# Layer 0's 1x1 filters of a four-layer convolution kernel: three split products a tap on the full array, or full precision on quarters of it

## The chip, the cores and the metric

One core of a Trainium2 chip. The metric is device time in microseconds (us) of one execution of the whole kernel; the span of the trace is the time from its first to its last instruction.

## The reference, cut to what matters

Four convolution layers on x, 8 samples of 64 channels of 128 x 128 in float32, with group normalisation between them. The change concerns layer 0 (K = 3, C = 64):

```python
x0 = conv2d(x, w0, b0, pad=1)
x1 = conv2d(x0, w1, b1, pad=1, groups=c)
m = jnp.mean(x0, axis=(2, 3))
x2 = jax.lax.conv_general_dilated(m[:, None, :], w2, ...) + b2[None, :, None]
out = x1 + x2[:, 0, :, None, None]
fil = jnp.einsum('oc,bchw->bohw', w3[:, :, 0, 0], out) + b3[None, :, None, None]
filter_x = fil.reshape(b, c, K * K, h, w)
xp = jnp.pad(x0, ((0, 0), (0, 0), (1, 1), (1, 1)))
unfold_x = jnp.stack([xp[:, :, i:i + h, j:j + w] for i in range(3) for j in range(3)], axis=2)
out = jnp.sum(unfold_x * filter_x, axis=2)
out = jnp.where(out >= 0, out, 0.2 * out)
out = conv2d(out, wf, bf, pad=1) + pre
```

So w3 makes, out of each pixel's 64 values, nine filter values a channel, and each multiplies one of the nine neighbours of x0.

## The kernel before

The program runs in stages, one after the other: `layer0_statistics` (reads all of x once, and casts the weights), `layer0_convolutions`, `layer1_analyse` and `layer1_refine` (a spectral layer), and `layers2_and_3`. The change touches the first two.

**Layout of layer 0.** Partitions 0 to 63 (LO) hold the 64 channels of one row of a pair, 64 to 127 (UP) those of the other row. Even row pairs (X0E) and odd pairs (X0O, TO) are kept apart, and a copy across halves by DMA turns one into the other. A tile is SL = 4 row pairs, 4 x 128 = 512 columns; a sample has 16, the stage 128. Weights are laid out block diagonal, 128 x 128: the same 64 x 64 matrix for both halves, and zeros in the other two quarters.

**Precision.** w0, w3 and wf, and what they multiply, are split into a rounded part and the rest, both float32r (`_hi` and `_lo`; XH and XL, YH and YL, TH and TL), and each product is made of three: hi x hi, hi x lo, lo x hi. For w3 and Y: ScalarE casts YH (L474), VectorE subtracts YL (L599), and TensorE issues three matmuls of 512 columns a tap (L544), 27 a tile. The first convolution (w0) and the last (wf) have 6 weight matrices each, 18 matmuls a tile (L513).

**The turn.** `pipeline` (L249) lays the stages of different tiles into one body. Its offsets say which tile each stage works on: on TensorE w0 is 5 tiles ahead, w3 (`main`) at 0, wf 4 behind. Apart from the first and last turns, the body is in a hardware loop with two tiles a round, semaphore values in registers. Engines are tied by semaphores alone:

- TensorE: per tap k three w3 matmuls into bank `p3[k % 3]`, after the product of tap k - 3 (`mult_done`), then some of w0 or wf by the tables FIRST and FINAL.
- VectorE: per tap the product `p3` x neighbour of x0 into PR (L586), then one tap of the depthwise w1 for the tile 2 ahead, in PSUM (L595); also YL, the leaky rectifier `c_te` (L604) and the final sum `c_out` (L610).
- GpSimd: the sum of the nine products (L415, L422, L427), and the low parts TL (L437) and XL (L441).
- ScalarE: normalisation, casts and moves from PSUM. ScalarE's cast `c_xh` (L494) needs the load of x.
- SyncE's queue, in this order a turn: x0 across halves (L382, L383), the rectified tile across halves (L386, L387; it waits for `c_te`), the store (L391), the loads `c_xr` (L396) and `c_x` (L401).

In layers 1 to 3, which stay as they are, three lines of TensorE matter for the prediction. L1793 is layer 3's convolution with plain float32 operands, on the full array. L1073 (`inverse_pairs`) does, for four channels, four matmuls into partitions 0 to 31, 32 to 63, 64 to 95 and 96 to 127, each with other moving data of 128 columns, plain float32:

```python
for n in range(CT):
    for j in range(4):
        last = pe.matmul(psum[F * j:F * j + F, n * W:(n + 1) * W], S[:, :, CT * t + n], basis[:, j, :],
```

L1083 (`inverse_row_halves`) does three products in float32r, each on partitions 0 to 63 and then on 64 to 127, the halves into two different banks.

## Time and profile before

| | |
|---|---|
| median of 3 runs | 3745.77 us (3744.23 to 3752.74) |
| the profiled execution | 3741.1 us |
| its span | 3738.9 us, mean granted clock 0.956 |
| TensorE matmul, busy | 3206.0 us (86%), 23384 instructions |
| TensorE weight loads | 2427.2 us (65%) |
| VectorE | 2845.4 us (76%) |
| ScalarE | 1424.4 us (38%) |
| GpSimd | 2361.5 us (63%) |

How to read it: the stages have different limits, so a share over the whole span says little. In rows of the profile a line is engine, operation, out<-in, shape and count, then busy us, mean ns of one, and the idle time before it with its releaser. `128*64` behind a matmul is the rows and columns of the array in use. Matmuls overlap, so the time from one start to the next is their price, not the duration of one. PEld is the weight load, SPq the queue on SyncE. A plain float32 matmul shows as two records. Tiles are named without their numbers: `c_p` is `p0` and `p3`, `c_pf` the bank of wf, `c_to` TO, `c_te` TE, `w_hi` the rounded weights of w0 and w3.

### The profile page before, as it was taken

The numbers are of one execution on the slowest core, as the hardware profiler recorded it, in microseconds if no ns is written. First come the engines' busy times: TensorE is split into PE (matmuls) and PEld (weight loads), VectorE is DVE, ScalarE is ACT, GpSimd is POOL, SyncE is SP. The second block draws the span as 40 slices with busy tenths as digits, with TensorE's granted clock in tenths as the row PEclk, the third lists the DMA queues.
The fourth block names the chain that finished last, engine by engine and source line by source line (L and its number), as shares of the span: only waits on it lengthen the run. The fifth ranks groups of instructions, "written<-read, shape, count | busy, mean of one in ns | idle before, by whom it ended". The sixth has DMA issues, their size and how long they took to land. (4 is left out here: it accounts for less than half of the span.)

```text
span 3738.9 us, 75174 instructions
## 1 busy us (share of the span) xinstructions
PE 3206.0 (86%) x23384; PEld 2427.2 (65%) x23384; DVE 2845.4 (76%) x4717; ACT 1424.4 (38%) x2349; POOL 2361.5 (63%) x1289
## 2 busy tenths in 40 slices
PE   0079999999999999999999675678755899999997
PEld 0068888888888888888887575566653555555553
DVE  4569999999999999999999564477744666666661
ACT  0033433333433333333333121277603544444442
POOL 0059988988898998888888400145404555655563
PEclk9999999999999999999999976899977999999998
DMA  9723333333333333333333459764582476776668
GB/s 217 167 67 95 89 94 97 89 94 97 90 96 96 89 96 96 89 97 95 89 95 83 155 207 212 170 154 148 121 159 89 98 172 176 184 177 171 169 146 191
DMA packets 600136, 478.11 MB, mean 128 GB/s; under 512 B 104656, under 2 KB 516112, under 8 KB 595088
## 3 DMA queue, kind: packets, MB, share of 16 engines
q1 hardware_dynamic: 549728, 437.97, 48.4%
q10 hardware_dynamic: 50224, 37.50, 3.4%
q8 instruction: 138, 2.26, 0.3%
q14 instruction: 46, 0.38, 0.0%
HBM read 258.28 MB, written 71.30 MB: 88 GB/s over the span
## 5 line engine op out<-in xcount | busy, mean ns | idle before, releaser
L415 POOL TENSOR_TENSOR c_pr<-c_pr 128x1024 f32<-128x1024 f32 x384 | 960.8, 2502 | 31.3 <-DVE c_pr L586 11.8
L586 DVE SCALAR_TENSOR_TENSOR c_pr<-c_p,b3p,c_x0o 128x512 f32<-128x512 f32 x640 | 476.5, 746 | 82.0 <-PE c_p L544 73.4
L595 DVE SCALAR_TENSOR_TENSOR c_py<-c_x0o,c_w,c_py 128x512 f32<-128x512 f32 x640 | 477.5, 746 | 24.0 <-ACT c_py L461 23.7
L544 PE MATMUL c_p<-c_yh,w_hi 128*128 128x512 f32 x1152 | 456.9, 397 | 7.5 <-DVE c_pr L586 6.3
L544 PE MATMUL c_p<-c_yl,w_hi 128*128 128x512 f32 x1152 | 455.6, 396 | 0.0
L544 PE MATMUL c_p<-c_yh,w_lo 128*128 128x512 f32 x1152 | 454.6, 395 | 0.0
L1793 PE MATMUL s_pc<-s_gw,s_b 128*128 128x512 f32 x960 | 431.3, 600 | 13.4 <-DMA s_gw<-s_g 11.1
L1291 POOL TENSOR_TENSOR r_out<-r_x,r_out 128x1024 f32<-128x1024 f32 x64 | 153.8, 2403 | 447.5 <-DVE r_out L1360 441.3
L441 POOL TENSOR_TENSOR c_xl<-c_x,c_xh 128x650 fp32r<-128x650 f32 x128 | 217.5, 1699 | 272.3 <-ACT c_xh L494 271.8
L470 ACT ACTIVATE c_th<-c_to 128x650 fp32r (+1 forms) x128 | 95.9, 749 | 642.9 <-PE c_pf L513 564.8
L1793 PEld LDWEIGHTS s_pc<-s_gw,s_b 128*128 128x128 f32 x960 | 176.8, 190 | 231.1 <-issue 214.1
L1734 POOL TENSOR_TENSOR s_x<-s_x,s_ob 128x512 f32<-128x512 f32 x128 | 195.8, 1557 | 204.9 <-DMA s_ob<-s_ow 204.8
L513 PE MATMUL c_p<-c_xh,w_hi 128*128 128x512 f32 x768 | 306.5, 399 | 15.1 <-POOL c_xl L441 12.4
L513 PE MATMUL c_pf<-c_th,wf_hi 128*128 128x512 f32 x768 | 306.3, 399 | 9.1 <-DVE c_out L610 9.1
L513 PE MATMUL c_p<-c_xl,w_hi 128*128 128x512 f32 x768 | 306.1, 399 | 0.0
L513 PE MATMUL c_pf<-c_th,wf_lo 128*128 128x512 f32 x768 | 305.8, 398 | 0.0
L513 PE MATMUL c_pf<-c_tl,wf_hi 128*128 128x512 f32 x768 | 305.6, 398 | 0.0
L513 PE MATMUL c_p<-c_xh,w_lo 128*128 128x512 f32 x768 | 305.4, 398 | 0.0
L586 DVE SCALAR_TENSOR_TENSOR c_pr<-c_p,b3p,c_x0e 128x512 f32<-128x512 f32 x384 | 286.4, 746 | 8.7 <-PE c_p L544 0.5
L595 DVE SCALAR_TENSOR_TENSOR c_py<-c_x0e,c_w,c_py 128x512 f32<-128x512 f32 x384 | 286.9, 747 | 0.2
L483 ACT ACTIVATE c_x<-c_x,gn 128x640 f32<-128x640 f32 x128 | 118.4, 925 | 432.3 <-DMA c_x<-in_x_rows_dram 432.2
L544 PEld LDWEIGHTS c_p<-c_yh,w_hi 128*128 128x128 f32 x1152 | 217.3, 189 | 70.7 <-DVE c_pr L586 11.9
(221 smaller groups left out, 6886.9 us busy)
## 6 DMA issues: line engine op xcount, KB each, us to landing
s_gw<-s_g SPq DMA_DIRECT2D x160, 272.0 KB, 5.3
c_x<-in_x_rows_dram SPq DMA_DIRECT2D x256, 160.0 KB, 3.2
c_x0o<-c_x0e SPq DMA_DIRECT2D x256, 130.0 KB, 2.4
st_x<-in_x_dram SPq DMA_DIRECT2D x64, 512.0 KB, 15.8
c_to<-c_te SPq DMA_DIRECT2D x256, 128.0 KB, 2.5
c_xr<-in_x_dram SPq DMA_DIRECT2D x256, 128.0 KB, 2.9
x<-c_out SPq DMA_DIRECT2D x256, 128.0 KB, 2.5
a_x<-x SPq DMA_DIRECT2D x64, 512.0 KB, 7.6
```

What stands on the lines that cost most here:

```text
L415: pool.tensor_tensor(PR[:, 2 * k:2 * k + 2, :], PR[:, 2 * k - 2:2 * k, :], PR[:, 2 * k:2 * k + 2, :], ALU.add).then_inc(add_done, 1)
L441: pool.tensor_tensor(XL[:, x.s, :, :], XT[:, x.s, :, :], XH[:, x.s, :, :], ALU.subtract).then_inc(xl_done, 1)
L470: act.activation(TH[:, ts.s, :, :], TO[:, at(ts, SL + 1), :], ACT.Copy).then_inc(th_done, 1)
L483: act.activation(XT[:, x.s, :, 1:W + 1], XT[:, x.s, :, 1:W + 1], ACT.Identity, scale=t.gn0[:, 0, bass.ds(x.b, 1)], bias=t.gn0[:, 1, bass.d ...
L513: ins = pe.matmul(psum[:, :], w[:, tap, :], x[:, s, d:d + SL, dx:dx + W], start=(n == 0), stop=(n == 17))
L544: last = pe.matmul(p3[k % 3][:, :], w[:, k, :], y[:, m.s, :], start=(n == 0), stop=(n == 2))
L586: dve.scalar_tensor_tensor(rows(PR[:, k, :] if k < 8 else PL[:, m.s, :]), rows(p3[k % 3][:, :]), t.b3p[:, bass.ds(m.b, 1), k], shifted(m, ...
L595: dve.scalar_tensor_tensor(y, shifted(d, k), w1[:, k:k + 1], y, ALU.mult, ALU.add)\
L1291: pool.tensor_tensor(d, pairs(s1, n), d, ALU.subtract).then_inc(diff_done, 1)
L1734: ins = pool.tensor_tensor(x, x, OB[:, g % 2, :, c:c + CT, :].rearrange("p f c j -> p c j f"), ALU.add)
L1793: ins = pe.matmul(pC[u % 3][:, :], B3[:, kind, quad, :], GW[:, strip_of(u)[1], :, quad:quad + QUADS], start=(quad == 0), stop=(quad == 2))
```

## The change

- w3 is no longer split. Its plain float32 weights are loaded straight into the tile that held the high part (`w3`), and ScalarE and GpSimd cast two sets of weights in place of three.
- Y is kept in plain float32 (ScalarE's copy from PSUM stays, VectorE's subtraction goes), and SyncE's queue copies it across halves into YS, two DMAs a tile.
- The taps go in pairs. `two_taps` fills bank `a` for tap k and bank `b` for tap k + 1 with four matmuls of 64 x 64: the LO rows of the array hold the filters of tap k, the UP rows those of tap k + 1, in both column halves; LO columns of a bank get one row of the pair, UP columns the other, by Y or YS. It waits for the product of tap k - 2. Tap 8 goes alone on the full array (`one_tap`).
- The tables FIRST and FINAL spread w0 and wf over five steps: 7, 7, 4 and 4, 7, 7.
- `pipeline` writes every turn out, with constants; no loop is left in this stage.

```diff
@@ -49,7 +49,7 @@
         V2 = sb("st_v2", [P, 9, B])
         w0blk = sb("st_w0blk", [P, 6, P])
         wfblk = sb("st_wfblk", [P, 6, P])
-        w3blk = sb("st_w3blk", [P, 9, P])
+        w3 = t.w3[0][:, :, :].bitcast(F32)
         taps = sb("st_w0taps", [P, 9, C])
         grp = sb("st_grp", [P, P])
         band = sb("st_band", [C, P])
@@ -113,10 +113,10 @@
                              (ER[C:P, :, :], t.x[:, :, H - 1, :].rearrange("b c w -> c b w"))):
                 act.dma_start(dst, src).then_inc(const_in, 16)
                 n += 16
-            for dst, src in ((w3blk, t.w3blk), (w0blk, t.w0blk), (wfblk, t.wfblk)):
+            for dst, src in ((w3, t.w3blk), (w0blk, t.w0blk), (wfblk, t.wfblk)):
                 act.dma_start(dst[:, :, :], src).then_inc(weights_in, 16)
             act.wait_ge(weights_in, 48)
-            for w, parts in ((w3blk, t.w3), (w0blk, t.w0), (wfblk, t.wf)):
+            for w, parts in ((w0blk, t.w0), (wfblk, t.wf)):
                 act.activation(parts[0][:, :, :], w[:, :, :], mybir.ActivationFunctionType.Copy)\
                     .then_inc(weights_hi, 1)
             act.wait_ge(chain, C_VAR)
@@ -133,11 +133,11 @@
 
         @block.gpsimd
         def _(pool):
-            for n, (w, parts) in enumerate(((w3blk, t.w3), (w0blk, t.w0), (wfblk, t.wf))):
+            for n, (w, parts) in enumerate(((w0blk, t.w0), (wfblk, t.wf))):
                 pool.wait_ge(weights_hi, n + 1)
                 pool.tensor_tensor(parts[1][:, :, :], w[:, :, :], parts[0][:, :, :], ALU.subtract)\
                     .then_inc(weights_lo, 1)
-            pool.wait_ge(weights_lo, 3)
+            pool.wait_ge(weights_lo, 2)
 
         @block.tensor
         def _(pe):
@@ -237,33 +237,16 @@
...
-        for u in range(2):
-            body({k: Tile(n, lo + u + o, per_sample) for k, o in offsets.items()})
-    for g in range(hi, tiles - min(offsets.values())):
-        straight(g)
+    def __init__(self, n, per_sample):
+        self.n = n
+        self.half, self.s = divmod(n, 2)
+        self.b, self.i = divmod(n, per_sample)
+
+
+def pipeline(tiles, per_sample, offsets, body):
+
+    for g in range(-max(offsets.values()), tiles - min(offsets.values())):
+        body({k: Tile(g + o, per_sample) if 0 <= g + o < tiles else None for k, o in offsets.items()})
 
 
 def wait(eng, sem, value):
@@ -308,8 +291,8 @@
         XL = sb("c_xl", [P, 2, SL + 1, WP], F32R)
         X0E = sb("c_x0e", [P, RING * SL, WP])
         X0O = sb("c_x0o", [P, H // 2 + 1, WP])
-        YH = sb("c_yh", [P, 2, SL * W], F32R)
-        YL = sb("c_yl", [P, 2, SL * W], F32R)
+        Y = sb("c_y", [P, 2, SL * W])
+        YS = sb("c_ys", [P, 2, SL * W])
         PR = sb("c_pr", [P, 8, SL * W])
         PL = sb("c_pl", [P, 2, SL * W])
         AC = sb("c_ac", [P, 2, SL * W])
@@ -381,6 +364,11 @@
                     wait(sp, x0_odd[x0.s], 32 * x0.half)
                     sp.dma_start(X0O[UP, at(x0), :], X0E[LO, in_ring(x0), :]).then_inc(x0_odd[x0.s], 16)
                     sp.dma_start(X0O[LO, at(x0, off=1), :], X0E[UP, in_ring(x0), :]).then_inc(x0_odd[x0.s], 16)
+                if y := at_stage["y"]:
+                    sp.wait_ge(y_done, y.n + 1)
+                    wait(sp, y_odd[y.s], 32 * y.half)
+                    sp.dma_start(YS[UP, y.s, :], Y[LO, y.s, :]).then_inc(y_odd[y.s], 16)
+                    sp.dma_start(YS[LO, y.s, :], Y[UP, y.s, :]).then_inc(y_odd[y.s], 16)
                 if l := at_stage["lrelu"]:
                     sp.wait_ge(lrelu_done, l.n + 1)
                     sp.dma_start(TO[UP, at(l), 1:W + 1], rows(TE[LO, l.s, :])).then_inc(t_odd[l.s], 16)
@@ -401,7 +389,7 @@
                         sp.dma_start(XT[half, x.s, :, 1:W + 1],
                                      odd_rows[e, x.b, :, bass.ds(x.i * SL, SL + 1), :]).then_inc(xt_in[x.s], 16)
 
-            pipeline(sp, TILES, PER, {"xt": 7, "x0": 4, "lrelu": -1, "xr": -3, "fin": -5}, body)
+            pipeline(TILES, PER, {"xt": 7, "x0": 4, "y": 1, "lrelu": -1, "xr": -3, "fin": -5}, body)
             for s in range(2):
                 sp.wait_ge(stored[s], 32 * TILES // 2)
@@ -457,21 +445,21 @@
                 if d := at_stage["dw"]:
 
                     act.wait_ge(x0_odd[d.s], 32 * d.half + 32)
-                    wait(act, yl_done, d.n - 1)
+                    wait(act, y_done, d.n - 1)
                     act.activation(rows(pY[d.s][:, :]), X0O[:, at(d), 0:W], ACT.Copy, scale=w1[:, 0:1])\
                         .then_inc(y0_done, 1)
                 if ts := at_stage["tsplit"]:
 
                     nxt = ts.half + (ts.s + 1) // 2
                     act.wait_ge(t_odd[ts.s], 32 * ts.half + 32)
-                    if not (isinstance(ts.n, int) and ts.n == TILES - 1):
+                    if ts.n < TILES - 1:
                         act.wait_ge(t_odd[1 - ts.s], 32 * nxt + 32)
                     wait(act, wf_done, ts.n - 1)
                     act.activation(TH[:, ts.s, :, :], TO[:, at(ts, SL + 1), :], ACT.Copy).then_inc(th_done, 1)
-                if y := at_stage["ysplit"]:
+                if y := at_stage["y"]:
                     act.wait_ge(dw_done, 8 * y.n + 8)
                     wait(act, w3_done, 9 * y.n - 9)
-                    act.activation(YH[:, y.s, :], pY[y.s][:, :], ACT.Copy).then_inc(yh_done, 1)
+                    act.activation(Y[:, y.s, :], pY[y.s][:, :], ACT.Copy).then_inc(y_done, 1)
                 if x0 := at_stage["x0"]:
 
 
@@ -516,39 +504,50 @@
                         ins.then_inc(done, 1)
 
             def first_conv(a, todo):
-                if todo.start == 0:
+                if todo and todo.start == 0:
                     pe.wait_ge(xh_done, a.n + 1)
                     pe.wait_ge(xl_done, a.n + 1)
                     wait(pe, x0_out, a.n - 1)
                 conv_part(p0[a.s], *t.w0, XH, XL, a.s, todo, w0_done)
 
             def final_conv(f, todo):
-                if todo.start == 0:
+                if todo and todo.start == 0:
                     pe.wait_ge(th_done, f.n + 1)
                     pe.wait_ge(tl_done, f.n + 1)
                     wait(pe, fin_done, f.n)
                 conv_part(pf, *t.wf, TH, TL, f.s, todo, wf_done)
 
-            FIRST = (range(0, 4), range(4, 8), range(8, 12), range(12, 16), range(16, 18)) + (range(1, 1),) * 4
-            FINAL = (range(1, 1),) * 4 + (range(0, 2), range(2, 6), range(6, 10), range(10, 14), range(14, 18))
+            def two_taps(m, k):
+
+
+                wait(pe, mult_done, 9 * m.n + (k + -1))
+                a, b = p3[k % 3], p3[(k + 1) % 3]
+                both = dict(start=True, stop=True)
+                pe.matmul(a[LO, :], w3[LO, k, LO], Y[LO, m.s, :], **both)
+                pe.matmul(b[UP, :], w3[UP, k + 1, UP], Y[UP, m.s, :], **both)
+                pe.matmul(a[UP, :], w3[LO, k, LO], YS[LO, m.s, :], **both)
+                pe.matmul(b[LO, :], w3[UP, k + 1, UP], YS[UP, m.s, :], **both).then_inc(w3_done, 2)
+
+            def one_tap(m, k):
+                wait(pe, mult_done, 9 * m.n + (k + -2))
+                pe.matmul(p3[k % 3][:, :], w3[:, k, :], Y[:, m.s, :], start=True, stop=True).then_inc(w3_done, 1)
+
+            FIRST = (range(0, 7), range(7, 14), range(14, 18), range(0, 0), range(0, 0))
+            FINAL = (range(0, 0), range(0, 0), range(0, 4), range(4, 11), range(11, 18))
 
             def body(at_stage):
                 m, a, f = at_stage["main"], at_stage["w0"], at_stage["wf"]
                 if m:
-                    pe.wait_ge(yh_done, m.n + 1)
-                    pe.wait_ge(yl_done, m.n + 1)
-                for k in range(TAPS):
+                    pe.wait_ge(y_odd[m.s], 32 * m.half + 32)
+                for j in range(5):
                     if m:
-                        wait(pe, mult_done, 9 * m.n + (k - 2))
-                        for n, (w, y) in enumerate(((w3h, YH), (w3h, YL), (w3l, YH))):
-                            last = pe.matmul(p3[k % 3][:, :], w[:, k, :], y[:, m.s, :], start=(n == 0), stop=(n == 2))
-                        last.then_inc(w3_done, 1)
+                        two_taps(m, 2 * j) if j < 4 else one_tap(m, 8)
                     if a:
-                        first_conv(a, FIRST[k])
+                        first_conv(a, FIRST[j])
                     if f:
-                        final_conv(f, FINAL[k])
-
-            pipeline(pe, TILES, PER, {"w0": 5, "main": 0, "wf": -4}, body)
+                        final_conv(f, FINAL[j])
+
+            pipeline(TILES, PER, {"w0": 5, "main": 0, "wf": -4}, body)
 
         @block.vector
         def _(dve):
@@ -594,10 +593,6 @@
                             dve.wait_ge(dw_done, 8 * d.n + (k - 1))
                         dve.scalar_tensor_tensor(y, shifted(d, k), w1[:, k:k + 1], y, ALU.mult, ALU.add)\
                             .then_inc(dw_done, 1)
-                    if k == 3 and (y := at_stage["ysplit"]):
-                        dve.wait_ge(yh_done, y.n + 1)
-                        dve.tensor_tensor(YL[:, y.s, :], pY[y.s][:, :], YH[:, y.s, :], ALU.subtract)\
-                            .then_inc(yl_done, 1)
                     if k == 4 and (l := at_stage["lrelu"]):
                         dve.wait_ge(add_done, 5 * l.n + 5)
                         wait(dve, t_odd[l.s], 32 * l.half)
```

The other engines' calls of `pipeline` lose their engine argument, and the stages and semaphores are renamed to fit.

**TensorE, in the middle of a tile's taps, before.** `c_yh` and `c_yl` are the two parts of Y:

```order
L544 MATMUL c_p<-c_yh,w_hi 128x512
L544 MATMUL c_p<-c_yl,w_hi 128x512
L544 MATMUL c_p<-c_yh,w_lo 128x512
L513 MATMUL c_pf<-c_th,wf_lo 128x512
L513 MATMUL c_pf<-c_th,wf_hi 128x512
L513 MATMUL c_pf<-c_tl,wf_hi 128x512
L513 MATMUL c_pf<-c_th,wf_lo 128x512
L544 MATMUL c_p<-c_yh,w_hi 128x512
```

Three w3 matmuls stand between four of a convolution, all on the full array.

**TensorE, first two pairs of taps of a tile, after the change.** `c_y` is Y and `c_ys` YS:

```order
L526 MATMUL c_p<-c_y,w_hi 64x512
L527 MATMUL c_p<-c_y,w_hi 64x512
L528 MATMUL c_p<-c_ys,w_hi 64x512
L529 MATMUL c_p<-c_ys,w_hi 64x512
L501 MATMUL c_p<-c_xh,w_hi 128x512
L501 MATMUL c_p<-c_xl,w_hi 128x512
L501 MATMUL c_p<-c_xh,w_lo 128x512
L501 MATMUL c_p<-c_xh,w_hi 128x512
L501 MATMUL c_p<-c_xl,w_hi 128x512
L501 MATMUL c_p<-c_xh,w_lo 128x512
L501 MATMUL c_p<-c_xh,w_hi 128x512
L526 MATMUL c_p<-c_y,w_hi 64x512
```

Four quarter matmuls now stand before seven full-array ones, so the array changes shape twice a pair.

**SyncE's queue, one turn, after the change:**

```order
L365 DMA c_x0o<-c_x0e 64x520
L366 DMA c_x0o<-c_x0e 64x520
L370 DMA c_ys<-c_y 64x512
L371 DMA c_ys<-c_y 64x512
L374 DMA c_to<-c_te 64x4x128
L375 DMA c_to<-c_te 64x4x128
L379 DMA x<-c_out 64x4x128 x2
L384 DMA c_xr<-in_x_dram 64x4x128 x2
L389 DMA c_x<-in_x_rows_dram 64x5x128 x2
```

The two copies of Y are new; they go between the pair for x0 and the pair for `c_to`.

## Rows read from the trace of the kernel before

**Rows 1.** The page: 40 slices of the span, TensorE and its granted clock, in tenths.

```profile
PE   0079999999999999999999675678755899999997
...
PEclk9999999999999999999999976899977999999998
```

**Rows 2.** Busy time of each engine in a stretch; (x) counts instructions.

```profile
core 0: us, PE busy (x) PEld busy (x) DVE busy (x) ACT busy (x) POOL busy (x), PEclk, DMA share, GB/s
...
1000.00:1950.00 950.00, 950.00 (x4064) 764.19 (x4063) 895.56 (x1290) 363.69 (x579) 851.35 (x453) 1.00 0.38 94
```

**Rows 3.** Groups by line, 300 to 1900 us: busy us, mean ns | idle before.

```profile
L415 POOL TENSOR_TENSOR c_pr<-c_pr 128x1024 f32<-128x1024 f32 x326 | 817.2, 2507 | 18.5 <-DVE c_pr L586 1.6
L595 DVE SCALAR_TENSOR_TENSOR c_py<-c_x0o,c_w,c_py 128x512 f32<-128x512 f32 x543 | 405.1, 746 | 0.0
...
L544 PE MATMUL c_p<-c_yl,w_hi 128*128 128x512 f32 x978 | 386.6, 395 | 0.0
...
L441 POOL TENSOR_TENSOR c_xl<-c_x,c_xh 128x650 fp32r<-128x650 f32 x109 | 185.9, 1706 | 126.6 <-ACT c_xh L494 126.2
...
L604 DVE SCALAR_TENSOR_TENSOR c_te<-c_ac 128x512 f32<-128x512 f32 x109 | 141.4, 1298 | 0.0
...
L599 DVE TENSOR_TENSOR c_yl<-c_py,c_yh 128x512 fp32r<-128x512 f32 x109 | 74.7, 685 | 0.0
```

**Rows 4.** Waits, 300 to 1900 us: total us, times, longest.

```profile
POOL c_xl L441 <- ACT c_xh L494: 126.2, 89, 2.3
DVE c_pr L586 <- PE c_p L544: 65.4, 126, 0.7
```

**Rows 5.** Timeline: eleven full-precision passes in a row, no change of shape.

```profile
2949.68 4.88 PE L1793 MATMUL s_pc<-s_gw,s_b 128*128 128x512 f32 x11
```

**Rows 6.** The page: groups by line, full-precision convolution of layer 3.

```profile
L1793 PE MATMUL s_pc<-s_gw,s_b 128*128 128x512 f32 x960 | 431.3, 600 | 13.4 <-DMA s_gw<-s_g 11.1
```

**Rows 7.** Timeline of TensorE, spectral stage: start us, us from first start to last end.

```profile
2921.36 2.84 PE L1793 MATMUL s_pc<-s_gw,s_b 128*128 128x512 f32 x6
2924.14 1.14 PE L1073 MATMUL s_pz<-s_icols,s_s 128*32 128x128 f32 x32
2925.20 0.50 PE L1083 MATMUL s_pa<-s_zh,s_iparts 64*128 64x512 f32 x2
2925.55 0.39 PE L1083 MATMUL s_pa<-s_zl,s_iparts 64*128 64x512 f32 x2
2925.78 0.39 PE L1083 MATMUL s_pa<-s_zh,s_iparts 64*128 64x512 f32 x2
2926.10 2.84 PE L1793 MATMUL s_pc<-s_gw,s_b 128*128 128x512 f32 x6
```

**Rows 8.** Tile `s_pz` alone in three short stretches of it.

```profile
2924.13:2924.17 0.04, 0.03 (x4) 0.03 (x4) 0.00 (x0) 0.00 (x0) 1.00 0.00 0
2924.17:2924.30 0.13, 0.13 (x4) 0.13 (x8) 0.00 (x0) 0.00 (x0) 1.00 0.00 0
2924.30:2924.35 0.05, 0.05 (x8) 0.05 (x11) 0.00 (x0) 0.00 (x0) 1.00 0.00 0
```

**Rows 9.** Timeline of VectorE: taps alternate with the depthwise convolution.

```profile
1013.01 0.74 DVE L586 SCALAR_TENSOR_TENSOR c_pr<-c_p,b3p,c_x0e 128x512 f32<-128x512 f32 x1
1013.67 0.74 DVE L595 SCALAR_TENSOR_TENSOR c_py<-c_x0e,c_w,c_py 128x512 f32<-128x512 f32 x1
```

**Rows 10.** Waits of the queue on SyncE, same stretch.

```profile
SPq L386 <- DVE c_te L604: 592.0, 109, 8.2
```

**Rows 11.** Timeline of the DMA queue on SyncE within one tile.

```profile
990.33 0.58 SPq L382 DMA_DIRECT2D c_x0o<-c_x0e  x1
991.15 0.57 SPq L383 DMA_DIRECT2D c_x0o<-c_x0e  x1
998.17 0.65 SPq L386 DMA_DIRECT2D c_to<-c_te  x1
```

**Rows 12.** The page: DMA issues, median us to landing.

```profile
c_to<-c_te SPq DMA_DIRECT2D x256, 128.0 KB, 2.5
```

More of the change, by code:

```diff
@@ L155, in _ @@
             for k in range(9):
-                last = pe.matmul(p3[:, k * B:(k + 1) * B], w3blk[:, k, :], X2[:, :], start=True, stop=True)
+                last = pe.matmul(p3[:, k * B:(k + 1) * B], w3[:, k, :], X2[:, :], start=True, stop=True)
             last.then_inc(b3_done, 1)
@@ L237 @@
 class Tile:
-    def __init__(self, pair, offset, per_sample):
-        self.n = 2 * pair + offset if offset else 2 * pair
-        self.half = pair + offset // 2 if offset // 2 else pair
-        self.s = offset % 2
-        self.i = self.n % per_sample
-        self.b = self.n // per_sample
-def pipeline(eng, tiles, per_sample, offsets, body):
-    lo, hi = -min(offsets.values()) + 2, tiles - max(offsets.values())
-    hi -= (hi - lo) % 2
-    def straight(g):
-        body({k: Tile((g + o) // 2, (g + o) % 2, per_sample) if 0 <= g + o < tiles else None
-              for k, o in offsets.items()})
-    for g in range(-max(offsets.values()), lo):
-        straight(g)
-    with eng.Fori(0, (hi - lo) // 2) as n:
-        for u in range(2):
-            body({k: Tile(n, lo + u + o, per_sample) for k, o in offsets.items()})
-    for g in range(hi, tiles - min(offsets.values())):
-        straight(g)
+    def __init__(self, n, per_sample):
[5 more added lines that the diff above has]
+        body({k: Tile(g + o, per_sample) if 0 <= g + o < tiles else None for k, o in offsets.items()})
 def wait(eng, sem, value):
@@ L340, in layer0_convolutions @@
         dw_done = sem("c_dw_done")
-        yh_done = sem("c_yh_done")
+        y_done = sem("c_y_done")
         y0_done = sem("c_y0_done")
-        yl_done = sem("c_yl_done")
+        y_odd = [sem(f"c_y_odd{s}") for s in range(2)]
         w3_done = sem("c_w3_done")
@@ L447, in body @@
                     add(m, 3)
-            pipeline(pool, TILES, PER, {"norm": 6, "main": 0, "sum": -1, "tsplit": -3}, body)
+            pipeline(TILES, PER, {"norm": 6, "main": 0, "sum": -1, "tsplit": -3}, body)
         @block.scalar
@@ L499, in body @@
                         .then_inc(res_done, 1)
-            pipeline(act, TILES, PER, {"norm": 6, "x0": 4, "dw": 2, "ysplit": 1, "tsplit": -3, "res": -4}, body)
+            pipeline(TILES, PER, {"norm": 6, "x0": 4, "dw": 2, "y": 1, "tsplit": -3, "res": -4}, body)
         @block.tensor
         def _(pe):
-            w3h, w3l = t.w3
+            w3 = t.w3[0][:, :, :].bitcast(F32)
             def conv_part(psum, wh, wl, xh, xl, s, todo, done):
@@ L578, in body @@
                     dve.wait_ge(x0_odd[d.s], 32 * d.half + 32)
-                    if not (isinstance(d.n, int) and d.n == TILES - 1):
+                    if d.n < TILES - 1:
                         dve.wait_ge(x0_odd[1 - d.s], 32 * nxt + 32)
@@ L610, in body @@
                         dve.tensor_tensor(OUT[:, f.s, :], pf[:, :], XR[:, f.s, :], ALU.add).then_inc(fin_done, 1)
-            pipeline(dve, TILES, PER, {"dw": 2, "ysplit": 1, "main": 0, "lrelu": -1, "fin": -5}, body)
+            pipeline(TILES, PER, {"dw": 2, "main": 0, "lrelu": -1, "fin": -5}, body)
 CT = 4
```

## The prediction

> **What bounds the kernel now.** I first read where TensorE is busy. It is full from the second tenth of the span to past the middle, at a granted clock of 9 or more tenths of 2.4 GHz [rows 1]. That is layer 0's convolution stage, which the change rewrites. In its middle 950 us TensorE is busy for all 950 us and starts 4064 matmuls, one every 950 / 4064 = 0.2338 us [rows 2]. A tile of four row pairs issues 27 + 18 + 18 = 63, so a tile takes 63 x 0.2338 = 14.73 us, and 128 tiles about 1885 us. VectorE is busy for 895.56 / 950 of that, 13.9 us a tile, and GpSimd for 851.35 / 950, 13.2 us [rows 2]. Both lie close behind: the waits show VectorE waiting for the w3 matmuls for 65.4 us in 1600, GpSimd for `c_xh` for 126.2 us over 109 tiles (1.16 us each), and no long wait of TensorE [rows 3, 4]. TensorE is the bound, and a tile can gain 0.8 us or so before GpSimd starts to press.
>
> **What leaves TensorE.** Per tile, nine times three float32r products of w3: 27 x 0.2338 = 6.31 us. The 36 products of the first and final convolutions stay, 36 x 0.2338 = 8.42 us.
>
> **What comes.** Four blocks of two taps, each of four full-precision matmuls on 64 x 64 quarters, and one full-array matmul for tap 8. The price of a full-precision matmul is in layer 3's convolution, whose operands are plain float32. It is recorded as two passes. Eleven passes in a row take 4.88 us from the first start to the last end, and one lasts 0.60 us [rows 5, 6], so passes start (4.88 - 0.60) / 10 = 0.428 us apart, and a matmul of 512 columns costs 0.856 us. Unpacked, that is dearer than three float32r products (0.70 us). The gain must come from packing: two taps for one price.
>
> Do quarters run together? No row has a 64 x 64 tile. The nearest are two. L1073 runs 16 full-precision matmuls of 128 columns on four column strips, 32 passes. One after another they would take 32 x 0.428 / 4 = 3.4 us; the next work starts after 2925.20 - 2924.14 = 1.06 us [rows 7]. In short stretches, four passes start within 40 ns, none in the next 130 ns, four more in the next 50 [rows 8]. So four strips, with different moving data, run at once in full precision. L1083 runs float32r on two row halves that write different banks: two start at 2925.55, two at 2925.78, as far apart as single ones [rows 7]. So row halves run together too. The change uses both splits at once, and keeps the row halves in different banks (`a` for LO, `b` for UP). I take four at once: 2 x 0.428 = 0.856 us of streaming a block.
>
> What does a change of shape cost? In rows 7 three blocks follow each other, each in another shape. The six passes of L1793 should take 6 x 0.428 = 2.57 us and take 2924.14 - 2921.36 = 2.78. L1073 should take 8 x 0.107 = 0.86 and takes 1.06. L1083 should take 3 x 0.234 = 0.70 and takes 2926.10 - 2925.20 = 0.90. Each pays about 0.20 us for one change. Part of it (2925.55 - 2925.20 - 0.234 = 0.11) is the first weights, not yet loaded; the rest, 0.09, is the array running empty. The Trainium skill, "TensorEngine Tiling (Array Packing)", Key Properties, says that changing the tiling mode drains TensorE; these rows agree, and it speaks against a change that alternates quarters with full-array convolutions eight times a tile. I take 0.19 a change, since weights 64 columns wide load a little sooner than 128. The bounds are 0.09 (weights hidden) and 0.25.
>
> A block then costs 0.856 + 2 x 0.19 = 1.24 us. Tap 8 is full array, as its neighbours: 0.86 us, no change of shape. **TensorE's tile: 8.42 + 4 x 1.24 + 0.86 = 14.24 us**, 0.49 less than now; 128 x 0.49 = 63 us.
>
> **Does anything else take the bound?** VectorE loses the subtraction L599, 0.685 us: 13.9 - 0.7 = 13.2 us. GpSimd keeps its 13.2 us. Both fit under 14.24, with about 1 us free. A pair of taps arrives together now, with only three banks. Block k waits for the product of tap k - 2. VectorE's operations start 0.66 us apart [rows 9]; after tap k - 2 it still has one depthwise step, tap k - 1 and another depthwise step, 1.97 us, before it wants tap k. The block delivers it some 1.05 us (0.856 + 0.19) after its start, so TensorE may come 0.9 us late before VectorE stands. VectorE, with 1 us a tile to spare, will run up against its input and wait a little, as now, and so free each bank in time.
>
> The copy of Y to the other half is two new DMAs per tile on SyncE's queue, behind the x0 pair and ahead of the wait for `c_te`. The queue idles there: 592.0 us over 109 tiles, 5.4 us each [rows 10], between 991.15 + 0.57 and 998.17 in one tile [rows 11]. Two issues cost 2 x 0.65 = 1.3 us, so the pairs queued behind, `c_to`, the store, `c_xr` and `c_x`, are not late. The same kind of copy lands in 2.5 us [rows 12]. ScalarE writes Y early in the turn before the one that uses it, so some 8 us are left. If that cover were gone, TensorE would stand for up to 1.3 + 2.5 = 3.8 us a tile. Once, at the start, it may be on the path: I add 3 us (bounds 0 and 4).
>
> The loop was not felt by TensorE (950 of 950 us busy), so writing it out gains nothing there; SyncE loses address work, off the path. Bound: 0 to 0.05 us a tile either way. The splitting of w3 that goes from ScalarE and GpSimd lies under the statistics, while VectorE reads all of x: nothing.
>
> **Sum.** 3741.1 us of the profiled execution - 63 + 3 = 3681. The median of the three runs is 3745.77, 4.7 more, so I forecast **3686 us** for the median.
>
> **Rivals.**
> - *Cheap changes, GpSimd next.* If a change costs 0.09, a block is 1.04 and TensorE's tile 13.4 us; GpSimd with 13.2 plus some waits then sets about 13.5. Gain 128 x 1.23 = 157: 3746 - 157 + 3 = 3592. For it: weights could load ahead. Against it: three blocks of rows 7 pay 0.20. Chance 0.10.
> - *Another loop holds the tile.* GpSimd's 1.16 us wait for `c_xh` hangs on the x load behind SyncE's wait for `c_te`. If that ring were as long as a tile, nothing would come: 3746. Against it: the load is issued a whole turn ahead. Chance 0.06.
> - *Dear blocks.* The point of no gain is (14.73 - 9.28) / 4 = 1.36 us a block, only 0.12 above mine. If the weights of both passes are exposed in all quarters, 0.11 + 0.11 more, a block costs 1.46: 128 x 4 x 0.10 = 50 slower, 3746 + 50 + 3 = 3799. Against it: the second pass has 0.43 us to load behind. Chance 0.08.
> - *Halves in turn (the other side).* Column strips share a round, but the two row halves of the quarters do not when each is also split in columns. A block streams 4 x 0.428 = 1.71, with changes 2.09; the tile is 17.65, 2.92 more: 3746 + 374 + 3 = 4123. It decides wherever a block exceeds 1.36. For it: no row shows both splits. Against: each alone works. Chance 0.09.
> - *Passes in strict order.* If a quarter's second pass must end its first before the next quarter may start, the eight passes need five rounds, 2.14 us, 2.52 with changes: a tile of 19.36, 4.63 more: 3746 + 593 + 3 = 4342. Rows 8 speak against it, as four strips start in 40 ns. Chance 0.05. The Trainium skill, "TensorE: Matmul & The Clock Gate", Part 3, The mechanism, says that matmuls keep strict program order in start and end; by that rule this case would hold.
>
> **How the numbers follow.** My own case has 0.62. With 0.14 and 0.25 a change it spans 3633 to 3745. Faster by over 0.2% (7.5 us, about what a measurement of this kernel can tell from no change): 0.62 + 0.10 = 0.72. Within it: 0.06. Slower: 0.08 + 0.09 + 0.05 = 0.22. The range runs from 3605, which takes most of the first rival, to 3765, which takes in the second and the near part of the dear blocks; the packed-in-turn cases stay out.
>
> **What would show it.** In the new profile: a block's four quarters starting together in two rounds 0.43 us apart; the next convolution matmul 1.2 to 1.3 us after a block's first; TensorE still full with 14.2 us a tile; VectorE waiting a little for `c_p`; no wait for `c_ys`. Quarters that start one after another, or TensorE waiting for `c_pr`, would prove me wrong.

## The result, and the profile after

| | us |
|---|---|
| before, median of 4 runs | 3745.0 (3742.85 to 3752.74) |
| after, median of 4 runs | 3659.89 (3656.54 to 3665.26) |
| ratio, with its 95% interval | 0.977 (0.9751 to 0.979) |
| profiled execution before, after | 3741.1, 3656.99 |
| span before, after | 3738.9, 3655.2 |

The change is faster by 85 us, where 60 were forecast. The two profiled executions differ by 84 us, and the comparison below is of these.

The page of the kernel after, TensorE and its clock in 40 slices, against [rows 1]:

```profile
PE   0079999999999999999999676677664999999997
...
PEclk9999999999999999999999888899886999999998
```

The middle of layer 0, 1000 to 1950 us, against [rows 2]; columns are us, then busy us and (x) instructions of TensorE, its weight loads, VectorE, ScalarE and GpSimd, then the granted clock:

```profile
1000.00:1950.00 950.00, 949.85 (x4675) 511.05 (x4674) 904.75 (x1268) 375.33 (x601) 868.86 (x469) 1.00 0.48 116
```

TensorE is still full, at the same clock of 2.4 GHz. Its time has fewer weight loads in it (511 us of 950 for 764).

One block of two taps in TensorE's timeline (start us, duration us):

```profile
1000.58 0.41 PE L501 MATMUL c_p<-c_xh,w_lo 128*128 128x512 f32 x1
1000.82 0.39 PE L501 MATMUL c_p<-c_xh,w_hi 128*128 128x512 f32 x1
1001.14 0.64 PE L526 MATMUL c_p<-c_y,w_hi 64*64 64x512 f32 x1
1001.15 0.64 PE L527 MATMUL c_p<-c_y,w_hi 64*64 64x512 f32 x1
1001.16 0.64 PE L528 MATMUL c_p<-c_ys,w_hi 64*64 64x512 f32 x1
1001.16 0.64 PE L529 MATMUL c_p<-c_ys,w_hi 64*64 64x512 f32 x1
1001.62 0.59 PE L526 MATMUL c_p<-c_y,w_hi 64*64 64x512 f32 x1
...
1001.64 0.59 PE L529 MATMUL c_p<-c_ys,w_hi 64*64 64x512 f32 x1
1002.16 0.50 PE L501 MATMUL c_p<-c_xl,w_hi 128*128 128x512 f32 x1
1002.50 0.40 PE L501 MATMUL c_p<-c_xh,w_lo 128*128 128x512 f32 x1
1002.74 0.40 PE L501 MATMUL c_p<-c_xh,w_hi 128*128 128x512 f32 x1
```

The four quarters start within 20 ns of each other (1001.14 to 1001.16), and their second passes again together, 0.48 us later. So four quarters are one round, and a block is two. The first round takes 0.48 where a pass streams for 0.428, and from the second to the next convolution matmul it is 0.54. The last full-array matmul starts at 1000.82 and the first quarter at 1001.14: 0.32 where the normal step is 0.234. The first full-array matmul behind the block starts at 1002.16, the next 0.34 later. The block takes 1.02 from start to start; with 0.09 ahead of it and 0.10 behind it that is 1.21 us. I had 1.24. Over all 267 blocks from 1000 to 1950 us the trace gives 1.22 on average.

The tile's time is read from one operation that each tile has once, the leaky rectifier: its first and last start, before and after:

```profile
L604 DVE SCALAR_TENSOR_TENSOR c_te<-c_ac x128: 683/1290/2712, 250.1 to 2101.7; 128x512 f32<-128x512 f32 x128
```

```profile
L599 DVE SCALAR_TENSOR_TENSOR c_te<-c_ac x128: 681/1352/2915, 250.8 to 2049.6; 128x512 f32<-128x512 f32 x128
```

That is 127 steps in 1851.6 us before and 1798.8 after, 52.8 us less, and layer 0 ends 52 us earlier. The rectifier's starts in between show two parts. From tile 7 to 117 a tile takes 1620.7 / 110 = 14.73 us before and 1566.3 / 110 = 14.24 after, and 14.24 is what the sum gave; over 127 steps it would be 63 us. The first seven steps take 98.2 us before and 100.1 after, the last ten 132.6 and 132.4, where 3.3 and 4.4 us less would be in proportion. There the pipeline fills and drains and TensorE is not full (before, it is busy for 93.2 of 98 us and for 126.1 of 132), and what is taken from it shows less.

Waits from 300 to 1800 us, against [rows 4], and groups by line, against [rows 3]:

```profile
DVE c_pr L585 <- PE c_p L529: 57.6, 63, 1.7
POOL c_pr L403 <- DVE c_pr L585: 55.9, 73, 1.3
...
PEld c_p L533 <- DVE c_pr L585: 9.5, 26, 0.5
```

```profile
L403 POOL TENSOR_TENSOR c_pr<-c_pr 128x1024 f32<-128x1024 f32 x316 | 785.3, 2485 | 76.0 <-DVE c_pr L585 55.9 <-POOL c_pr L403 0.4
...
L599 DVE SCALAR_TENSOR_TENSOR c_te<-c_ac 128x512 f32<-128x512 f32 x105 | 176.6, 1682 | 0.0
L429 POOL TENSOR_TENSOR c_xl<-c_x,c_xh 128x650 fp32r<-128x650 f32 x105 | 170.9, 1628 | 30.1 <-ACT c_xh L482 29.8
```

VectorE waits a little for `c_p`, as before. GpSimd's wait for `c_xh` has shrunk to 29.8 us in 105 tiles, and instead it waits 55.9 us for VectorE's products. TensorE's weight load for tap 8 (L533) waits 9.5 us in all for a product, 0.09 a tile. SyncE's queue still idles for 517.1 us ahead of `c_te` (592.0 in [rows 10], in a stretch 100 us longer):

```profile
SPq L374 <- DVE c_te L599: 517.1, 105, 6.7
```

**The other 32 us lie in layer 1**, which the change doesn't touch. The first matmul line of its analysis, first and last start, before and after:

```profile
L733 PE MATMUL a_pt<-a_rows,a_x x2048: 216/222/369, 2135.3 to 2316.7; 128*64 128x64 f32 x187
```

```profile
L728 PE MATMUL a_pt<-a_rows,a_x x2048: 217/222/370, 2083.4 to 2229.3; 128*64 128x64 f32 x187
```

181.4 us before, 145.9 after. TensorE's idle time ahead of this line shows why (busy us, mean ns | idle before, by releaser):

```profile
L733 PE MATMUL a_pt<-a_rows,a_x 128*64 128x64 f32 x2048 | 90.1, 260 | 44.4 <-issue 29.6 <-DMA a_factor<-a_mode_factor_const 14.0 <-DMA a_x<-x 0.7
```

```profile
L728 PE MATMUL a_pt<-a_rows,a_x 128*64 128x64 f32 x2048 | 79.3, 244 | 19.0 <-DMA a_factor<-a_mode_factor_const 14.2 <-issue 4.7
```

"issue" is idle time in which TensorE waited for no semaphore: 29.6 us before, 4.7 after. From the first to the last matmul of this line (2135 to 2317 us before, 2083 to 2230 after) TensorE, with some 3000 matmuls in both, is idle for 55 us before and 37 after, which is half of the difference. The other half is the same work run slower: it is busy for 126.8 us before and 110.0 after, at a mean granted clock of 0.75 and 0.86. No run sets the clock apart from the idle time.

In the middle of the stage, the DMA queues before (2200 to 2330 us) move instructions, packets of 16 KB; after (2170 to 2230 us) they move none:

```profile
q1 hardware_dynamic: 27235, 24.79, 82.0%
q8 instruction: 20, 0.33, 1.2%
```

```profile
q1 hardware_dynamic: 13302, 14.00, 90.3%
issues: line engine op xcount, KB each, median us to landing
```

Between the first and the last matmul of the line, queue q8 moves 28 such packets before and 11 after, and after the change none starts between 2151.6 and 2238.4 us. The gaps go with the packets: before, from 2270 to 2330 us, TensorE's six idle stretches of over 1 us without a releaser end at 2281.3, 2291.2, 2301.1, 2310.7, 2320.1 and 2329.9 us, each 2.7 to 3.2 us after the start of a packet.

### The profile page after: what moved, and what is told of

Its sections match the earlier page's. It is cut to its first block and busy times, and to the rows that moved or that the text cites. A ratio compares the mean times of both kernels' runs of the same rounds, so it can differ in the third digit from the quotient of the medians.

```text
span 3655.2 us, 65113 instructions
## 1 busy us (share of the span) xinstructions
PE 3125.2 (86%) x24280; PEld 1880.0 (51%) x24280; DVE 2807.0 (77%) x4589; ACT 1418.8 (39%) x2348; POOL 2334.7 (64%) x1288
## 5 line engine op out<-in xcount | busy, mean ns | idle before, releaser
L526 PE MATMUL c_p<-c_y,w_hi 64*64 64x512 f32 x1024 | 550.4, 618 | 18.3 <-DVE c_pr L585 16.4
L529 PE MATMUL c_p<-c_ys,w_hi 64*64 64x512 f32 x1024 | 551.1, 618 | 0.0
L528 PE MATMUL c_p<-c_ys,w_hi 64*64 64x512 f32 x1024 | 551.1, 618 | 0.0
L527 PE MATMUL c_p<-c_y,w_hi 64*64 64x512 f32 x1024 | 551.1, 618 | 0.0
L585 DVE SCALAR_TENSOR_TENSOR c_pr<-c_p,b3p,c_x0o 128x512 f32<-128x512 f32 x640 | 464.8, 743 | 76.5 <-PE c_p L529 72.8
L458 ACT ACTIVATE c_th<-c_to 128x650 fp32r<-128x650 f32 x128 | 95.7, 748 | 881.3 <-PE c_pf L501 850.0
L501 PE MATMUL c_pf<-c_th,wf_lo 128*128 128x512 f32 x768 | 356.0, 464 | 0.0
L501 PE MATMUL c_p<-c_xh,w_hi 128*128 128x512 f32 x768 | 319.4, 416 | 14.1 <-POOL c_xl L429 12.6
L501 PE MATMUL c_p<-c_xh,w_lo 128*128 128x512 f32 x768 | 320.2, 417 | 0.0
L501 PE MATMUL c_p<-c_xl,w_hi 128*128 128x512 f32 x768 | 319.3, 416 | 0.0
L501 PE MATMUL c_pf<-c_tl,wf_hi 128*128 128x512 f32 x768 | 318.4, 415 | 0.0
L1898 DVE COPY s_ow<-s_pc 128x512 f32<-128x512 f32 x160 | 108.7, 690 | 184.5 <-PE s_pc L1788 183.5
```

Source lines behind the costliest of these rows:

```text
L501: ins = pe.matmul(psum[:, :], w[:, tap, :], x[:, s, d:d + SL, dx:dx + W], start=(n == 0), stop=(n == 17))
L526: pe.matmul(a[LO, :], w3[LO, k, LO], Y[LO, m.s, :], **both)
L527: pe.matmul(b[UP, :], w3[UP, k + 1, UP], Y[UP, m.s, :], **both)
L528: pe.matmul(a[UP, :], w3[LO, k, LO], YS[LO, m.s, :], **both)
L529: pe.matmul(b[LO, :], w3[UP, k + 1, UP], YS[UP, m.s, :], **both).then_inc(w3_done, 2)
L585: dve.scalar_tensor_tensor(rows(PR[:, k, :] if k < 8 else PL[:, m.s, :]), rows(p3[k % 3][:, :]), t.b3p[:, bass.ds(m.b, 1), k], shifted(m, ...
```

## The experiments

The theory after the result has two halves. Layer 0: TensorE's tile, with its rounds and changes of shape, sets the gain. Layer 1: TensorE's instructions for the analysis loop are brought in again and again before, and stay after. The rivals are named with each run. Ratios are against the kernel before, run on the same chip.

**Writing out alone** (`e2_out`): the kernel before with the new `pipeline`.

```diff
-            pipeline(pe, TILES, PER, {"w0": 5, "main": 0, "wf": -4}, body)
+            pipeline(TILES, PER, {"w0": 5, "main": 0, "wf": -4}, body)
```

> The kernel before, with layer 0's convolution stage written out in place of the loop and nothing else. Theory 1 (TensorE's blocks make the gain in layer 0, and the 31 us that layer 1 got faster come from where its code lies, so from a different arrangement of instruction fetches): a tile stays at 14.7 us, layer 0's last c_out stays within 5 us of 2121 us, and layer 1's analysis (178 us from the first to the last a_pt/a_ph matmul of the samples before) moves by more than 5 us, either way. Rival 1 (layer 1 gets faster because of the quarter blocks or the full-precision weights): layer 1 as before within 3 us, total 3745 within 8 us. Rival 2 (writing out itself saves time in layer 0): a tile is under 14.6 us.

Measured: 3712.55 us, ratio 0.992 (0.9901 to 0.9938). The last `c_out` starts at 2118.9 us (2121.4 before), and a tile takes 14.75 us. So writing out does nothing for layer 0 and takes 32 us, all in layer 1: from its first to its last `a_pt` matmul, mixing included, 216.9 us for 247.6 (214.1 in the change). Rivals 1 and 2 fall: quarters and precision have no part in it. With this kernel as its base the change is worth 3712.6 - 3659.9 = 53 us, what layer 0 shows.

**No packing** (`e3_full`): full precision, one tap at a time on the full array, no copies of Y.

```diff
-                        two_taps(m, 2 * j) if j < 4 else one_tap(m, 8)
+                        for k in ((2 * j, 2 * j + 1) if j < 4 else (8,)):
+                            one_tap(m, k)
```

> The change without its packing: every tap is one full-precision matmul on the full array, and Y is not copied across halves. Theory 1: TensorE's tile is 36 x 0.2338 + 9 x 0.857 = 16.1 us, 1.4 more than before and 1.9 more than the change, so layer 0 is 128 x 1.9 = 240 us longer than in the change and the kernel takes about 3900 us. Rival (the gain comes from the dropped subtraction on VectorE or from the loop, and TensorE's precision mode matters little): under 3750 us.

Measured: 3886.74 us, ratio 1.0386 (1.0362 to 1.0409), and in the middle of layer 0:

```profile
1000.00:1950.00 950.00, 950.00 (x3168) 597.67 (x3167) 756.34 (x1114) 318.25 (x524) 745.03 (x410) 1.00 0.35 86
```

TensorE is full, and a tile takes 16.20 us (16.1 expected). Plain float32 alone would have made the kernel 143 us slower, 174 slower than the kernel before written out; the gain is the packing.

**Empty instructions ahead of layer 1** (`e4_nop128`, `e9_nop2048`): the kernel before with `pe.nop()` 128 and 2048 times ahead of the analysis.

> The kernel before with 128 empty instructions on TensorE ahead of layer 1's analysis, and nothing else. Theory 1 (instruction fetch, depending on where the code lies): layer 0 unchanged to 1 us, layer 1's analysis moves by more than 5 us either way, and the idle gaps of TensorE without a releaser fall elsewhere. Rival (the layer's time hangs on what layer 0 leaves behind, its clock or its DMAs): analysis unchanged to 3 us, total 3745 within 8 us.

> The kernel before with 2048 empty instructions on TensorE ahead of layer 1's analysis (128 did nothing). If it is the sheer place of TensorE's code in its stream, or straight code run between the two loops, that removes the gaps, layer 1's analysis gets 30 us shorter, against some 100 us that the empty instructions themselves may take; if it is the presence of the loop in layer 0, the analysis keeps its 248 us from the first to the last a_pt.

Measured: 3744.71 us, ratio 0.9999 (0.9989 to 1.0009), and 3746.07 us, 1.0 (0.9986 to 1.0013). These two tell nothing. The instruction transfers of the whole run (packets, MB, share), before and with 2048:

```profile
q8 instruction: 138, 2.26, 0.3%
```

```profile
q8 instruction: 139, 2.28, 0.3%
```

One packet of 16 KB more is no room for 2048 instructions, and they took no time, so the code was not moved as was meant; 1260 real instructions (ten tiles, in `e12_tail` below) bring six packets more, 144. The next runs move it with real tiles.

**Which engine's code** (`e7_pe_out`, `e8_pe_loop`): layer 0 of the kernel before written out for TensorE alone, and for all but TensorE.

```diff
-            pipeline(pe, TILES, PER, {"w0": 5, "main": 0, "wf": -4}, body)
+            pipeline_out(TILES, PER, {"w0": 5, "main": 0, "wf": -4}, body)
```

> The kernel before with layer 0's turns written out for TensorE alone; the other four engines keep their loop. Writing out all five engines made layer 1's analysis about 32 us shorter. Theory A (it is TensorE's instruction supply: the gaps without a releaser inside layer 1 depend on what TensorE's stream did before): the whole 30 us come, 3713 us. Theory B (another engine's stream, or the number of instruction transfers of all, matters): 3744 us, or a part of the gain.

> The mirror: the kernel before with layer 0 written out for all engines but TensorE. Theory A: nothing, 3744 us within 8. Theory B: most of the 30 us.

Measured: 3713.85 us, ratio 0.9909 (0.9889 to 0.9929), and 3743.36 us, 0.9989 (0.9977 to 1.0001). The same line of the analysis, first and last start, in the two:

```profile
L739 PE MATMUL a_pt<-a_rows,a_x x2048: 216/222/370, 2134.2 to 2283.1; 128*64 128x64 f32 x187
```

```profile
L739 PE MATMUL a_pt<-a_rows,a_x x2048: 216/222/370, 2135.0 to 2319.8; 128*64 128x64 f32 x187
```

148.9 us and, with TensorE in its loop, 184.8 us, as long as before (181.4) or a little longer; between them q8 moves 12 and 29 instruction packets. It is TensorE's stream alone.

**A loop and straight code behind it** (`e11_half`, `e14_fifty`, `e12_tail`): TensorE keeps its loop in layer 0 and has the last 60, 50 or 10 tiles of it written out.

```diff
-    hi -= (hi - lo) % 2
+    hi -= (hi - lo) % 2 + cut
```

> The kernel before, in which TensorE alone runs about half of layer 0's tiles in its loop and the 60 tiles behind it written out. In the kernel before, 16 KB instruction transfers go on all through layer 1's analysis; in the change, and with TensorE written out alone, they stop after its first rounds. Theory P (what counts is how much straight code, or at which place, lies between the loop of layer 0 and that of layer 1): the 31 us come, 3714 us. Theory L (a loop on TensorE in layer 0, wherever it is, keeps the analysis loop from staying on the chip): 3745 us.

> The same with 10 tiles written out behind the loop instead of 60, which moves the analysis loop of TensorE by 1260 instructions. Theory P with the amount of straight code deciding: little or nothing of the 31 us; with the place deciding: anything from 3714 to 3745 us, and not the same as with 60. Theory L: 3745 us.

> As with 60 and 10 tiles written out behind TensorE's loop in layer 0, with 50. The step from 60 to 50 moves the analysis loop by the same 1260 instructions as the step from 0 to 10. If enough straight code decides, the gain stays: about 3711 us, and the instruction transfers stop after the analysis' first rounds. If the place decides, the gain may go: 3745 us and transfers throughout.

Measured: 60 tiles 3710.02 us, ratio 0.9914 (0.9896 to 0.9932); 50 tiles 3714.87 us, 0.9915 (0.9892 to 0.9939); 10 tiles 3747.12 us, 1.0009 (0.9999 to 1.0019). The analysis' first line takes 149.7, 148.9 and 182.3 us. DMA queues in the analysis, 2220 to 2288 us, with 50 and with 10:

```profile
q1 hardware_dynamic: 14769, 14.75, 86.3%
issues: line engine op xcount, KB each, median us to landing
```

```profile
q1 hardware_dynamic: 9991, 12.33, 67.4%
q8 instruction: 10, 0.16, 1.0%
```

With 50 tiles the queues bring in no instructions in this stretch, with 10 they bring ten packets. A loop in layer 0 does no harm by itself, so theory L falls. The amount of straight code that TensorE has run ahead of the analysis loop fits all of these runs: 10 tiles are too few, 50 enough. That the place decides, and both 50 and 60 happen to be good ones, is not excluded by three points.

**The analysis written out** (`e13_ana_out`): the kernel before, with layer 1's loop on TensorE written out.

```diff
-            with pe.Fori(1, B // 2) as bb:
-                for s in range(2):
-                    body(2 * bb + s, s, 2 * bb + (s - 1))
+            for b in range(2, B):
+                body(b, b % 2, b - 1)
```

> The kernel before with layer 1's analysis written out on TensorE (6 more samples of straight code) and layer 0's loop kept. If the idle gaps are the price of bringing in instructions, straight code must bring in all of them: the analysis is as long as in the kernel before or longer (3745 to 3800 us). If the gaps come from the loop itself (its branch), they go: 3714 us or less.

Measured: 3723.64 us, ratio 0.9941 (0.9924 to 0.9957), which I had not expected:

```profile
L733 PE MATMUL a_pt<-a_rows,a_x x2048: 216/222/370, 2133.4 to 2289.8; 128*64 128x64 f32 x187
```

156.4 us: straight code must bring in every instruction once, and still does better than the loop before (181.4 us), if worse than the loop that stays (144 to 150 us). The instruction packets of q8 between the first and the last of these matmuls go the same way: 23 here, 28 in the kernel before, 11 or 12 in the change, `e2_out`, `e7_pe_out`, `e11_half` and `e14_fifty`. So in the kernel before the loop costs more than plain code would.

**No copies of Y** (`e10_no_ys`): the change, with Y read where YS is; it leaves out the exchange of the two rows.

> The change without the two copies of Y a tile: the blocks read Y where they would read YS, so that half of the filter values are of the wrong row, and SyncE's queue issues two DMAs less. Theory (the copies lie in idle time of the queue and cost nothing): 3660 us within 8. Rival (they delay the loads of x or load the DMA engines, and so GpSimd and VectorE): 10 to 60 us faster than the change.

Measured: 3657.11 us, ratio 0.9762 (0.9742 to 0.9781) beside the change's 0.977 (0.9751 to 0.979), and TensorE as full as with them:

```profile
1000.00:1950.00 950.00, 949.92 (x4677) 511.77 (x4676) 904.25 (x1272) 375.90 (x602) 870.51 (x469) 1.00 0.40 98
```

The last `c_out` starts at 2069.8 us, and at 2069.2 in the change. The copies are free, as forecast; the intervals would hide 7 us of the kernel's time, but layer 0 is as long without them.

**Fewer changes of shape** (`e6_four`): a fourth bank for the taps, taken from the first convolution; two blocks stand next to each other.

```diff
-        p0 = [ctx.enter_context(nc.psum_tensor(f"c_p0{s}", [P, SL * W], F32)) for s in range(2)]
-        p3 = [ctx.enter_context(nc.psum_tensor(f"c_p3{s}", [P, SL * W], F32)) for s in range(3)]
+        p0 = [ctx.enter_context(nc.psum_tensor(f"c_p0{s}", [P, SL * W], F32)) for s in range(1)] * 2
+        p3 = [ctx.enter_context(nc.psum_tensor(f"c_p3{s}", [P, SL * W], F32)) for s in range(4)]
...
-                wait(pe, mult_done, 9 * m.n + (k + -1))
-                a, b = p3[k % 3], p3[(k + 1) % 3]
+                n = 9 * m.n + k
+                wait(pe, mult_done, n - 2)
+                a, b = p3[n % 4], p3[(n + 1) % 4]
...
+            FIRST = (NONE, range(0, 14), NONE, range(14, 18), NONE)
+            FINAL = (NONE, NONE, NONE, range(0, 10), range(10, 18))
```

ScalarE's move of x0 out of its bank goes to the front of its turn, and the first convolution, with one bank left, now waits for the move of the tile before.

> A version after the change: four banks for the taps (one bank less for the first convolution), so that two blocks stand next to each other and the array changes shape 4 times a tile in place of 8; ScalarE moves x0 out first in its turn. Theory 1: four changes of shape less are worth 4 x 0.19 = 0.76 us on TensorE, 14.24 - 0.76 = 13.5 us; GpSimd with 13.2 us of work and the banks, which now want every product before the second block, keep the tile at 13.6 to 13.9, so layer 0 is 45 to 80 us shorter: 3580 to 3615 us. Rival (changes of shape cost little, the bound is the exchange of banks between TensorE and VectorE): a tile of 14.2 us or more, no gain.

Measured: 3597.9 us, ratio 0.9615 (0.9599 to 0.9631), 62 us less than the change. A double block in TensorE's timeline (the first quarter of each round), the middle of layer 0, and two groups by line, 300 to 1800 us:

```profile
1002.00 0.40 PE L501 MATMUL c_p<-c_xl,w_hi 128*128 128x512 f32 x1
1002.33 0.64 PE L527 MATMUL c_p<-c_y,w_hi 64*64 64x512 f32 x1
...
1002.81 0.59 PE L527 MATMUL c_p<-c_y,w_hi 64*64 64x512 f32 x1
...
1003.24 0.59 PE L527 MATMUL c_p<-c_y,w_hi 64*64 64x512 f32 x1
...
1003.67 0.59 PE L527 MATMUL c_p<-c_y,w_hi 64*64 64x512 f32 x1
...
1004.21 0.50 PE L501 MATMUL c_p<-c_xh,w_lo 128*128 128x512 f32 x1
1004.55 0.40 PE L501 MATMUL c_p<-c_xh,w_hi 128*128 128x512 f32 x1
```

```profile
1000.00:1950.00 950.00, 936.73 (x4809) 542.30 (x4808) 947.93 (x1320) 390.57 (x608) 909.87 (x485) 1.00 0.49 119
```

```profile
L429 POOL TENSOR_TENSOR c_xl<-c_x,c_xh 128x650 fp32r<-128x650 f32 x110 | 224.8, 2044 | 1.5 <-ACT c_xh L482 1.3
L602 DVE SCALAR_TENSOR_TENSOR c_te<-c_ac 128x512 f32<-128x512 f32 x110 | 208.5, 1895 | 1.2 <-POOL c_ac L415 1.2
```

The four rounds start 0.48, 0.43 and 0.43 us apart: only the first round is longer than its streaming. From the last full-array matmul to the second one behind it is 0.33 + 1.88 + 0.34 us; less two full-array steps and four rounds of 0.428 that leaves 0.37 for two changes of shape. A tile takes 1503.2 / 110 = 13.67 us, of which TensorE is busy 936.73 / 950, 13.48 us. That is 0.76 less than the change's 14.24 for four changes of shape, 0.19 each. The theory's 13.5, and its 13.6 to 13.9 for the tile, hold. Of its two reasons for the difference the banks fit, as TensorE is idle for 13 us of 950 and waits for VectorE's products; GpSimd does not, with 13.1 us of work a tile. Now VectorE is full, 947.93 of 950 us: its rectifier `c_te`, 1.30 us on average in [rows 3], takes 1.90 us here, and GpSimd's `c_xl` 2.04 for 1.71.

## Why the prediction was right, and where not

- **The bound.** TensorE held layer 0 before, and holds it after. Right.
- **Four quarters at once, 0.856 us of streaming.** Right: two rounds of four passes.
- **0.19 us a change of shape.** Right: 0.18 by the block's rows (1.21 - 0.86 = 0.35 for two), 0.18 to 0.19 by `e6_four`. This was the number to get right: at 0.25 the same sum gives no gain. One sign was wrong, though: the next convolution matmul was to start 1.2 to 1.3 us after a block's first and starts 1.02 after it, as 0.09 of the price stands ahead of the block and 0.11 behind the first full-array matmul. It was read from a stage which had nothing to do with the change but alternated shapes. What the Trainium skill says in "TensorEngine Tiling (Array Packing)", Key Properties, of the drain holds: 0.32 us from the last full-array matmul to the first quarter, for 0.234 in the same shape. The drain and the first weights together are small enough for this change.
- **The tile, 14.24 us.** Right, 14.24 measured, but that it is right to the hundredth is partly luck. With the block's 1.21 the sum gives 14.12. Of the 0.12 that are left up to 0.09 can be the wait at tap 8 for a product, which the sum did not have; the rest has no cause shown. TensorE waiting for `c_pr` was to prove me wrong: it waits, but far too little to set the tile.
- **128 times the gain of a tile.** Too much: layer 0 gained 52 us for 63, as the first seven and last ten steps gained nothing. The sum should have counted the full turns alone, 110 or so.
- **The copies of Y, at nothing.** Right (`e10_no_ys`). The 3 us at the start were less than what the edges lost.
- **VectorE and GpSimd with 1 us free.** Right for GpSimd, which is busy for 13.0 us a tile (868.86 / 950 of 14.24). VectorE is busy for 13.6 and not 13.2: it lost the subtraction, but its rectifier went from 1.30 to 1.68 us. It had 0.7 us free, which was enough. GpSimd's wait for `c_xh`, 1.16 us a tile before, shrank to 29.8 / 105 = 0.28, which was room for the shorter tile.
- **Writing out "gains nothing there".** This step failed; the sum has no term for layer 1. It was true of layer 0, where TensorE was busy for 950 of 950 us, and wrong for the kernel: 32 us came in layer 1. I looked only at the stage that the change writes, though the idle time without a releaser stood in layer 1's rows.
- **The rivals.** Halves in turn is refuted by the block's rows, the dear blocks by 1.21 us against 1.36, GpSimd as the next bound did not come into play at 14.24, and no other loop held the tile at 14.73. Passes in strict order is refuted too: a quarter's second pass would have come ahead of the next quarter's first; in the trace all four first passes start at 1001.14 to 1001.16 and all second ones at 1001.62 to 1001.64. The rule of "TensorE: Matmul & The Clock Gate" in the Trainium skill, Part 3, The mechanism, that matmuls start and end in program order, does not ask for that rival: taken for whole matmuls the trace agrees with it, as the four first passes and the four second ones each start in program order, L526 to L529, within 20 ns.

The forecast of 3686 us is 26 above the measured 3660: 32 us of layer 1 were missing from it, less the 8 by which layer 0 gained less than forecast, and 2 between the medians and profiles. So the forecast had the cause of the 53 us in layer 0, and more than a third of the gain came from one that it did not have.

## What to carry to other kernels

Before packing small filters into quarters of the array, price a block as rounds of streaming plus two changes of shape, from any stage of the same trace that already alternates shapes, and count how often the shape will change; here halving the changes was worth as much again as the packing (62 us and 53), at the price of a bank. When a loop is written out or shortened, look at the later stages of the same engine too: idle time with no releaser, and instruction packets in the DMA queues, point to a loop that is brought in again on each round.

## What the runs showed of the hardware

- Four plain float32 matmuls on 64 x 64 quarters, two row halves and two column halves with four different moving tiles, run in two rounds of 0.43 us each (0.48 the first behind another shape), as long as one such matmul on the full array.
- A change of shape costs 0.18 to 0.19 us of TensorE on average. Into the quarters it is 0.09 ahead of the first quarter and 0.05 behind its round; back to the full array it is 0.11 ahead of the first matmul and 0.11 behind it. Rounds in the same shape pay nothing.
- A loop of TensorE may have its instructions brought in for every round, or once: 181 to 185 us against 144 to 150 for the same work, by what TensorE ran before it; written out it takes 156. With 50 tiles of straight code ahead they stay, with 10 they don't. Why is open; no run here shows how much is kept or where.
- VectorE's rectifier, SBUF to SBUF, took 0.68, 1.30, 1.68 and 1.90 us on average where GpSimd was busy for 745 (`e3_full`), 851, 869 and 910 us of 950; the products and the depthwise steps, which read PSUM, stayed at 0.74 to 0.75 us. No run changes GpSimd's work alone, so that it is the cause is not shown.
